# Earlier staging for the scatter, expert rows in halves, and one shared batch moved behind the experts

## What was changed

`SH_FIRST` goes from 7 to 6: batch 6 of the shared network runs behind the experts, ahead of batch 7. ScalarE stages batches 5, 6 and 7 at earlier points of its program. The load of an expert's rows becomes two DMAs, one for each unit, with a semaphore each; TensorE waits for the half of its unit, GpSimd for both.

```diff
--- before.py
+++ after.py
@@ -52,7 +52,7 @@
 W_EX = 2 * DC * I_EXP + EB * D
 W_SH = 2 * DC * I_SH + SB * D
 ROUTED_FIRST = 4
-SH_FIRST = 7
+SH_FIRST = 6
 IN_DRAIN = 4
 XW = 272
 ROWS = TOPK * TOK
@@ -1285,7 +1285,7 @@
         route, r_exp, counted, prefix = sem("route"), sem("r_exp"), sem("counted"), sem("prefix")
         routed, z_rows = sem("routed"), sem("z_rows")
         sh_hi, sh_lo = sem("sh_hi"), sem("sh_lo")
-        xin_loaded = [sem(f"xin_loaded{q}") for q in range(2)]
+        xin_loaded = [[sem(f"xin_loaded{q}{h}") for h in range(2)] for q in range(2)]
         turned = sem("turned")
         xhi_ready, xlo_ready = sem("xhi_ready"), sem("xlo_ready")
         gu_ready, silu_ready, a_ready, ahi_ready, alo_ready = (
@@ -1347,7 +1347,8 @@
 
                     sp.wait_ge(turned, 2 * e - 2)
                     sp.wait_ge(out_found, e - 1)
-                sp.dma_start(xin[q][:], xs_rows[e]).then_inc(xin_loaded[q], 16)
+                for h in range(2):
+                    sp.dma_start(xin[q][:, h * XT:(h + 1) * XT, :], xs_rows[e][:, h * XT:(h + 1) * XT, :]).then_inc(xin_loaded[q][h], 16)
 
             sp.wait_ge(sh_lo, 2)
             load_weights(1, 1, False)
@@ -1382,7 +1383,8 @@
 
             for e in range(NE):
                 marks = lambda c: xin[e % 2][:, :, c]
-                pool.wait_ge(xin_loaded[e % 2], 16 * (e // 2 + 1))
+                for h in range(2):
+                    pool.wait_ge(xin_loaded[e % 2][h], 16 * (e // 2 + 1))
                 G.tensor_scalar(first[:, e, :], marks(D + 1), float(NE - e), float(OUT_OF_RANGE), ALU.is_equal, ALU.add).then_inc(first_found, 1)
                 pool.wait_ge(first_found, e + 1)
                 G.tensor_tensor(row[:, e, :], first[:, e, :], marks(D), ALU.add).then_inc(row_found, 1)
@@ -1630,11 +1632,12 @@
                 a_high_s(2, 2)
                 silu_s(3, 0)
                 a_high_s(2, 3)
+                z_of(ROUTED_FIRST + 1)
                 silu_s(3, 1)
                 a_high_s(3, 0)
                 silu_s(3, 2)
                 a_high_s(3, 1)
-                z_of(ROUTED_FIRST + 1)
+                z_of(ROUTED_FIRST + 2)
                 silu_s(3, 3)
                 a_high_s(3, 2)
                 x_high_s(IN_DRAIN)
@@ -1642,11 +1645,11 @@
                 for b in range(IN_DRAIN, SH_FIRST):
                     if b + 1 < SH_FIRST:
                         x_high_s(b + 1)
+                    if b == IN_DRAIN:
+                        z_of(ROUTED_FIRST + 3)
                     blocks(b)
                     if b == IN_DRAIN:
                         expert_weights(0, 0)
-                        z_of(ROUTED_FIRST + 2)
-                        z_of(ROUTED_FIRST + 3)
                 x_high_e(0, 0)
                 units(act, step)
                 y_of(0, UNITS - 2)
@@ -1719,8 +1722,7 @@
             def turn(i, r):
 
                 q = xin_of(r)
-                if r % 2 == 0:
-                    pe.wait_ge(xin_loaded[q], (i + (r // 4 + 1)) * 16)
+                pe.wait_ge(xin_loaded[q][r % 2], (i + (r // 4 + 1)) * 16)
                 if exists(i, r - 1):
                     pe.wait_ge(xlo_ready, job_e(i, r))
                 for t in range(XT):
```

## The computation

```python
def _L0_ffn_ref(hidden_states, gate_w, we_gate, we_up, we_down, ws_gate, ws_up, ws_down):
    ...
    scores = jax.nn.softmax(logits, axis=-1)
    topk_w, topk_idx = jax.lax.top_k(scores, K)              # K = 2 of E = 8
    capacity = math.ceil(CF * N * K / E)                     # 960 rows
    ...
    eo = jnp.einsum('nei,ehi->neh', jax.nn.silu(g) * u, we_down)
    y = jnp.einsum('neh,ne->nh', eo, comb)
    sh = jax.nn.silu(x @ ws_gate.T) * (x @ ws_up.T) @ ws_down.T
    return (y + sh).reshape(orig_shape)
...
h = h + _L0_ffn_ref(_layernorm(h, axis=-1), ...)
```

## Baseline

| what | value |
|---|---|
| median of 3 runs (625.09 to 626.36) | 625.36 us |
| the profiled execution: its own time, its span | 626.97 us, 625.2 us |
| TensorE (PE) busy | 484.3 us (77%) |
| VectorE (DVE) / ScalarE (ACT) / GpSimd (POOL) busy | 431.2 / 299.2 / 143.7 us |
| PE in L1728 (the turns) idle for DMA xin<-expert_rows, 340 to 625 us | 4.5 us in 6 waits, the longest 1.0 |
| matmuls of batch 7's hidden blocks, behind the experts | first at 586.4 us |
| add of a shared batch to H on DVE (L1457) | 0.95 us |
| combines of successive batches on DVE (L1471), in the chain | begin 2.50 us apart (605.27, 607.77, 610.27) |
| granted clock of PE, 375 to 450 and 570 to 600 us | 1.00 |

### One profiled run, no edit

One profiled execution on the slowest core, in us unless ns is written; L12 is line 12 of the kernel. 1 busy time (PEld: TensorE's weight loads), 2 busy tenths in 40 slices (PEclk: granted clock), 3 DMA queues, 4 the chain that ended last, 5 costly groups with the idle time before them and its releaser, 6 DMA issues.

```text
span 625.2 us, 11862 instructions
## 1 busy us (share of the span) xinstructions
PE 484.3 (77%) x4596; PEld 459.7 (74%) x4596; DVE 431.2 (69%) x1106; ACT 299.2 (48%) x537; POOL 143.7 (23%) x169
## 2 busy tenths in 40 slices
PE   0024451557999999999998899999999999999930
PEld 0023440457899999999998899999998888889930
DVE  4999872566789879788688656554755655556367
ACT  1611212544787786786893745543343344343300
POOL 1000001100000000000001764361045655546600
PEclk9999999857999999999996889999999999999985
DMA  5997315315021030220001321128426544651188
GB/s 132 415 419 265 90 37 168 48 14 169 9 26 18 10 25 10 18 26 2 0 2 61 107 99 55 55 82 164 110 91 170 114 117 114 162 121 52 48 329 277
DMA packets 39194, 66.13 MB, mean 106 GB/s; under 512 B 13940, under 2 KB 30968, under 8 KB 38888
## 3 DMA queue, kind: packets, MB, share of 16 engines
q1 hardware_dynamic: 29496, 49.29, 25.4%
q0 software_dynamic: 8576, 16.01, 11.3%
q10 hardware_dynamic: 1072, 0.15, 0.1%
HBM read 32.69 MB, written 34.44 MB: 107 GB/s over the span
## 4 chain that ended last, share of the span: by engine, by line
PE 46%; DMA 10%; DVE 9%; issue 7%; POOL 6%; ACT 4%; POOLq 0%; SPq 0%; DVEq 0%; ACTq 0%
DMA xin<-expert_rows 7%; PE blocks L934 7%; PE blocks L936 6%; PE blocks L935 6%; POOL expert_out L1396 5%; PE blocks L1675 4%; PE blocks L1676 3%; PE blocks L1677 3%; DVE H L1471 2%; PE turn L923 2%; PE rows L1700 2%; PE rows L1702 2%; PE rows L1701 2%; PE rows L929 2%; PE turn L1728 2%
## 5 line engine op out<-in xcount | busy, mean ns | idle before, releaser
L1396 POOL DMA_INDIRECT expert_out<-y_out,out_row x64 | 73.4, 1147 | 80.5 <-ACT y_out L1599 63.5
L372 PE MATMUL psK<-pw_re,l 64*32 64x64 f32 x896 | 26.5, 310 | 64.7 <-DVE pw_im L319 38.5
L1217 POOL DMA_INDIRECT expert_rows<-ring,slot_in x48 | 49.6, 1034 | 102.1 <-DVEq L731 68.6
L1577 ACT ACTIVATE silu_g<-blocks 128x384 f32<-128x384 f32 (+1 forms) x64 | 33.9, 530 | 71.9 <-PE blocks L1677 71.9
L372 PEld LDWEIGHTS psK<-pw_re,l 64*32 64x32 f32 x896 | 18.1, 140 | 67.3 <-issue 67.3
L1675 PE MATMUL blocks<-job_x_hi,ex_w 128*128 128x480 f32 x128 | 49.9, 390 | 0.0
L934 PE MATMUL blocks<-h_hi,w 128*128 128x384 f32 x128 | 45.2, 353 | 5.0 <-DVE w L591 4.5
L1677 PE MATMUL blocks<-job_x_hi,ex_w 128*128 128x480 f32 x128 | 48.9, 382 | 0.0
L1676 PE MATMUL blocks<-job_x_lo,ex_w 128*128 128x480 f32 x128 | 48.7, 380 | 0.0
L1675 PE MATMUL blocks<-job_x_hi,sh_w 128*128 128x384 f32 x128 | 45.6, 356 | 2.2 <-DVE act_a L1426 2.2
L549 POOL DMA_DIRECT2D H<-in_ln_bias x8 | 10.5, 1313 | 158.3 <-ACT xn L765 158.3
(11 more groups left out here) (234 smaller groups left out, 1501.3 us busy)
## 6 DMA issues: line engine op xcount, KB each, us to landing
expert_rows<-H SPq DMA_DIRECT2D x10, 816.0 KB, 17.9
xin<-expert_rows SPq DMA_DIRECT2D x8, 1020.0 KB, 7.8
raw<-in_ex_w SPq DMA_DIRECT2D x8, 768.0 KB, 9.5
expert_out<-H SPq DMA_DIRECT2D x7, 816.0 KB, 22.4
H<-in_ln_bias POOLq DMA_DIRECT2D x8, 384.0 KB, 7.4
out<-H SPq DMA_DIRECT2D x8, 384.0 KB, 6.5
raw<-in_raw_w SPq DMA_DIRECT2D x1, 2304.0 KB, 10.9
raw<-expert_out SPq DMA_DIRECT2D x3, 768.0 KB, 10.3
```

Of the source, the lines that this page charges most:

```text
L372: mm = pe.matmul(psK[32 * j:32 * j + 32, half, k % 4, g * NB:(g + 1) * NB], l4[o][r, slot, col].rearrange("p c a -> p (c a)"), (pw_re, pw_ ...
L1217: G.indirect_dma_start(out=xs[:, :], out_offset=bass.IndirectOffsetOnAxis(ap=slot_in[:, k, b * TB + t:b * TB + t + 1], axis=0), in_=z_stag ...
L1396: G.indirect_dma_start(out=eo[:, :], out_offset=bass.IndirectOffsetOnAxis(ap=out_row[:, e, h * XT + t:h * XT + t + 1], axis=0), in_=y_out[ ...
L1577: A.activation(silu_g[par][:, 0:w], psGU[:, 2 * par, 0:w], ACT.Silu).then_inc(silu_ready, 1)
```

## Measured

The edit saved 1.4% of the run time.

The changed kernel took 616.99 us (median of 4 runs, 615.68 to 618.61) against 625.86 us for the kernel before (4 runs, 625.09 to 626.38): a ratio of 0.986, 95% interval 0.9834 to 0.9887. That is 8.9 us less, where 12.9 us were forecast.

A forecast was written before the change was run, and what follows sets the result against it. The path was taken to run over GpSimd's scatter and first load, TensorE, then gathers and VectorE's combines. 13.3 us before and 4.5 in the experts make 17.8, about 5 given back: 12.9 less, 612.5 us, range 609.0 to 617.0.

The forecast's parts named there:

- the tail: After the experts: VectorE's combines, from 603.56 us before, keep the same work at 2.5 us a batch; about 5 us given back.
- Before the experts: GpSimd's scatter ends about 10.4 us sooner, the first half load lands near 420, TensorE's first turn moves up 13.3 us.
- In the experts: TensorE's waits for whole loads of 7.8 us end with halves landing near 5 us: minus 4.5 us.
- Behind the experts: Batch 6 begins near 568.6; its add lets the first combine begin near 590.7; the first gather, landing near 586, no longer decides.
- that meeting: At the first turn, TensorE is ready at about 420 us, just as the first expert rows come.
- upper end: 617.0 us: the case in which TensorE's 4.5 us of waits for loads in the experts stay.
- lower end: 609.0 us: the case of a shorter tail of stores, which meet fewer gathers.
- strongest way to slower: Half loads land 3.5 us later than now; TensorE waits 21 us over six turns, about 637 us; chance of slower 0.03.

## Afterwards

### Why the prediction was right in its mechanism and wrong in its size

The kernel takes 616.99 us where it took 625.86: 8.9 us less. The forecast was 612.5 us, 12.9 us less. The step that failed is the tail: it was said that the combines of the kernel before (VectorE adding the gathered rows, batch by batch) began at 603.56 us, held back by the gather, that "from there on VectorE's sequence has the same work", and that so only about 5 of the 17.8 us gained ahead of the tail are given back. They began at 600.17, and 7.6 us were given back.

**The main cause of the gain.** With six shared batches ahead of the experts, rows staged and scattered in time and loads in halves, TensorE starts the first expert 13.0 us sooner and runs through the experts without 4.8 us of gaps. Of these 17.8 us the tail gives back 7.6, since the moved batch now stands ahead of all eight combines. The whole gain needs all three parts: without the moved batch about half of it is left, and without either of the others nothing. Each row below is compared with runs of the kernel before made beside it (625.86, 625.52 or 625.76 us).

| kernel | median us | against the kernel before |
|---|---|---|
| all three parts, two sets of runs | 616.99 and 617.89 | 8.9 and 7.6 less |
| all three parts, and one combine put ahead of the add of batch 6 | 614.65 | 10.9 less |
| seven shared batches ahead (no batch moved) | 621.24 | 4.3 less |
| one load for all rows (no halves) | 626.77 | 1.0 more, interval includes no change |
| staging where it was | 629.63 | 4.1 more |
| sooner staging alone | 625.58 | 0.2 less, interval includes no change |

**Before the experts: right.** It was said that GpSimd's two waits for staged batches go, that the load begins about 10 us sooner, that its first half takes 5 us (an estimate), and that the first turn moves up by 13.3 us. GpSimd's idle times of 1.77 and 9.24 us went, the first half took 4.75 us, the load began 9.9 us sooner, and the first turn came 38.6 us behind the first scatter of batch 4 in place of 51.5: 13.0 us. With the staging where it was, TensorE waited 10.4 us for the rows; with the staging alone, the rows were early and TensorE was not.

**In the experts: right.** It was said that the halves end 4.5 us of waits for whole loads. From the first turn to the last it was 132.1 us before and 127.2 after: 4.8 us. With whole loads in the changed kernel, waits of 3.8 us came back in the loop, beside a first wait of 5.6 us. The first half took 4.75 us and the whole 7.79, so a half is not half as long. As an estimate from these two, and if the time grows evenly with the size, each half of 510 KB adds 3.0 us and 1.7 us are paid whatever the size; other loads were issued right behind both. The Trainium skill (DMA: Bandwidth & Descriptors, "Anatomy of one DMA — SWDGE (gpsimd) path") gives about 2.0 us of fixed cost for a transfer issued by GpSimd; these loads are issued by SyncE, and the estimate of 1.7 us is of that size. By the same section's 436 GB/s a half would add 1.2 us, as an estimate; the 3.0 us of the traces are what counts here.

**Behind the experts: the new wait right, the old one misread.** It was said that batch 6's add, waiting for TensorE, takes over from the gather, with the first combine at 590.7. It began at 589.66, or 590.9 when the 1.2 us by which this execution was early are put back. But the other end of the subtraction was misread. The chain of waits of the kernel before showed a gather of 7.44 us and a combine behind it at 603.56. A chain shows only the last wait; this was the second gather and batch 1's combine. In VectorE's own timeline batch 0's combine ran from 600.17, behind the first gather (issued at 595.70), while batch 1's rows were still under way. So from the last turn to the first combine it is 34.8 us before and 43.3 after: 8.5 us given back. Against that, VectorE's eight combines and the last add need 21.1 us after (589.66 to 610.8) and 22.0 before (600.17 to 622.2), since the wait of 0.79 us between two of them is gone; that leaves 7.6 us given back in place of 5. The sum with the measured terms is 13.0 + 4.8 - 8.5 + 0.9 = 10.2 us. Read rightly, the forecast's own numbers would have given 600.17 - 590.7 + 0.8 = 10.3 us, or about 615 us. The spans, counted from batch 4's first scatter, agree: 243.4 us before and 233.1 after, 10.3 us. Moving one combine ahead of batch 6's add put back the overlap that the kernel before had, and took the time to 614.65 us: this shows that VectorE's order of work, and not the transfers, holds the end of the changed kernel. With the batch not moved, the last turn is 60.0 us from the end, against 59.8 in the kernel before and 67.3 in the changed one.

**The rest, between 10.2 and 8.9 us, is only partly explained.** The forecast had the rows landing just as TensorE came free, and gave that meeting no price. In a second profile of the changed kernel the scatter had issues of 1.74 and 2.27 us where 0.98 is usual, the first turn waited 1.6 us in place of 0.2, and the difference of the spans was 9.1 us. Of the runs whose times make up each median at most one has a trace, so it isn't shown that the same happened in the others.

**The range.** Its upper end of 617.0 us stood for the case in which the 4.5 us of waits stay. The measured 616.99 us lies there by another way: the waits went, and the tail gave back more. That this brought it just to that bound and not past it is luck. Its lower end stood for a shorter tail of stores, and that did not come: from the last turn to the first gather it is 30.3 us in both kernels (565.36 to 595.70, and 546.36 to 576.74).

**The strongest way to slower did not come.** It had a half load taking as long as a whole one, so that TensorE waits longer at each expert. Taken over all sixteen, the halves have a median of 6.8 us to landing, more than the first half's 4.75, but TensorE waits for none of them in the loop.

### What to carry to other kernels

Read the start of a sequence from the engine's own timeline and count its items before subtracting; the chain of waits begins the story at the last wait, and here hid one combine of 2.6 us that had run earlier. Moving work from ahead of a phase to behind it pays only if the phase's inputs are there by then, and it pays less if the moved work then stands in the way of something that had overlapped. Here, with the batch moved and the loads halved but the staging left late, the kernel was 4.1 us slower than the kernel before. When two paths are brought to meet at the same moment, give the meeting a price, since a small delay of either can then reach the end: here 1.2 us of a slower scatter did.

### What the runs showed of the hardware that was not expected

A wait of TensorE costs more than its length once the clock has fallen. With the staging where it was, TensorE idled 10.4 us; the granted clock went from 1.00 to 0.50 (of the two levels 2.4 and 1.2 GHz), the eight matmuls of the first turn took 1.86 us in place of 1.04, and the next turn came 7.5 us behind the first in place of 5.3. With whole loads it idled 5.6 us and the same happened: 7.7 us in place of 5.3. In a second profile of the changed kernel a wait of 1.6 us left the clock at 1.00. The Trainium skill (TensorE: Matmul & The Clock Gate, "What's actually happening") says that the throttled state is the default and that activity releases it, and the three traces agree with that.

The issue of an indirect DMA of 128 rows on GpSimd is mostly 0.98 us, with 0.30 us to the next, but single ones took 1.67 us in one execution and 2.27 us in another of the same kernel.
